# A graph-attention layer and an eight-expert layer on eight cores: filler products, a power and two remainders moved, one unit gated from PSUM, a sum by accumulated transposes

## The chip, the cores and the metric

The kernel runs on the 8 cores of one Trainium2 chip. Each core has its own instruction queues for TensorE (PE; its weight loads are listed as PEld), VectorE (DVE), ScalarE (ACT), GpSimd (POOL) and SyncE (SP, which here issues the DMAs). An engine works off its own list in order; semaphores order the engines among each other. The metric is the device time in microseconds (us) of the slowest core, lower is better. The cores exchange nothing: core c computes 128 of the 1024 nodes, for all 8 batches.

## What is computed

```python
x = x + gnn(layernorm(x), adj, W, a)      # x: (8, 1024, 128), adj: (8, 1024, 1024)
x = x + ffn(layernorm(x), Wr, br, W1, ..., Wo, bo)

def gnn(x, adj, W, a):
    h = einsum('bnd,od->bno', x, W)
    e = (h @ a_left)[:, :, None] + (h @ a_right)[:, None, :]
    e = where(e > 0, e, 0.2 * e)
    alpha = softmax(where(adj == 0, -1e9, e), axis=-1)
    return einsum('bij,bjd->bid', alpha, h)

def ffn(x, ...):                          # 8 experts, every token goes through all of them
    w = softmax(mean(x, axis=0) @ Wr + br)      # routing, from the mean over the batches
    h = relu(bn1(einsum('bfd,edh->bfeh', x, W1) + b1))
    h = relu(bn2(einsum('bfeh,ehk->bfek', h, W2) + b2))
    y = einsum('bfeh,ehd->bfed', h, Wo) + bo
    return einsum('bfed,fe->bfd', y, w)
```

The kernel returns the last sum, with the nodes along one axis and the features along the partitions.

## The kernel before

**Front: attention, 8 batches.** For batch b, DVE takes the statistics of all 1024 nodes (`batch_stats`, four instructions L645) and their products with one vector (`node_sums`, eight products L651 whose two operands lie in SBUF, and one more in `own_sum`). POOL makes the variance (`variance`, L352), its power -1/2 (`rstd`, L362), the scaled node scores (`node_scores`, L370, and `own_score`, L377) and multiplies the nodes with their scales into `xs` (`scaled`, L384). PE spreads the scores over rows of PSUM and adds the mask (`row_scores`, L908 and L912), ACT forms the slope's part (`rising`, L487), DVE the scores and their maximum (`scores`, L674), ACT the exponentials; PE transposes them, ACT copies them back (`probsT`, L469), PE multiplies with `xs` (`attend`, L950) and projects (`project`, L958), DVE adds the residual (`residual`, L684). The lists of the engines are software-pipelined by hand: DVE works two batches ahead with statistics and products, POOL one batch ahead with `xs`. In DVE's list the scores of batch s are followed by the statistics and products of batch s + 2.

POOL's list begins with two small powers for the batch norms. The first, for layer 2, is needed at once by PE (`second_scales`); the second, for layer 1 (L425, the root of the first layer's scales), is used only behind `weights_lo(0)`, near the end of the front.

`keep_warm(n)` (L928) is n products of the identity with itself, two passes each, whose result nobody reads. They stand in PE's list where it would otherwise idle.

**The sum over tokens.** The routing needs the mean over batches of the normalised nodes, transposed. `sum_tokens` (L984, L987) adds three parts in PSUM by products with the identity; ACT copies the sum (`meanT`), PE multiplies with Wr, DVE and ACT make the softmax, and PE spreads the routing over 8 rows of tiles by transposes (L1128), which ACT copies to `route_b`.

**Back: experts.** The 8 experts times two halves of the tokens are 16 units k. Unit k is `layer1(k)` (three passes of 512 columns, L1000 to L1002: high part times high part, low times high, high times low), `relu1` on ACT (`a1`), `layer2(k)` (from unit 4 on the same three passes, L1022 to L1025), a gate on DVE (`gate`, L734: adds the shift, cuts at zero, multiplies with the routing; `a2_g`), and `layer3(k)` (L1036 to L1039). Each three-pass product needs its operand in two parts: the high part is a rounded copy (ACT, `round_a1` and `round_gated`, L469), the low part the difference, made by DVE (`remainder1`, L757, for layer 2; `remainder2`, L765, for layer 3), and the third pass of a product waits for it. POOL makes the low parts of the weights (`weights_lo`, `second_weights_lo` L406, Wo's L462).

For k < EARLY the gate reads `a2` in SBUF, which ACT's `relu2` (L534) filled, since the routing isn't there yet; later units are gated from PSUM directly. With a gate from PSUM, the layer 2 of unit k + 2, which takes the same bank, waits for the gate and not for the relu.

PE's list has one slot for each tick: `layer1(tick)`, then `layer3` of the unit three behind (two of them in some early ticks), then `layer2(tick - 1)`. ACT's list per tick is `relu1(tick)`, `round_a1(tick)` and `round_gated` of the units that `cast_in(tick)` names (one unit, tick - 2, from tick 11 on); before the change the roundings of gated units stand last up to tick 10 and first after it. DVE's list of gates and remainders is written out up to unit 7 and looped behind it.

## Time and profile before

| | us |
|---|---|
| median of the two runs shown | 97.47 (97.16 and 97.78) |
| profiled execution, device time | 97.07 |
| its span on the slowest core (core 5) | 95.2 |
| spans of the 8 cores | 94.8 to 95.2 (cores 2, 3, 4 and 5: 95.2) |
| busy on core 5: PE, DVE, ACT, POOL | 86.6, 77.9, 74.3, 54.5 |

The span runs from the first to the last instruction; the device time holds 1.9 us around it. The rows further down come from the same execution, on core 5 if no other core is named. A time at the head of a row counts from the start of the span. "Granted clock" is the share of TensorE's full clock (2.4 GHz) that the chip let through; the lower level is half of it.

### The profile page before, as it was taken

How to read it: one execution, taken by the hardware profiler on the slowest of the kernel's cores; microseconds unless marked ns; L12 is line 12 of the kernel's file. 1: busy time of each engine (PE TensorE's matmuls, PEld its weight loads, DVE VectorE, ACT ScalarE, POOL GpSimd, SP SyncE). 2: the span in 40 equal slices, each digit the busy share in tenths (PEclk: the TensorE clock that was granted, in tenths of full speed). 3: DMA queues.
4: the chain of work that ended last, by engine and by line, in shares of the span. 5: the costliest groups of instructions: out<-in, count | busy, mean ns of one | idle time of the engine just before them, and what ended most of it. 6: DMA issues, size and time to landing. Idle time of an engine off the chain costs nothing.

```text
span 95.2 us, 1850 instructions; the slowest of 8 cores (94.8 to 95.2 us)
## 1 busy us (share of the span) xinstructions
PE 86.6 (91%) x526; PEld 71.9 (76%) x526; DVE 77.9 (82%) x289; ACT 74.3 (78%) x132; POOL 54.5 (57%) x76
## 2 busy tenths in 40 slices
PE   3964799798999999999999999999999999999980
PEld 3953599797988979999688957787566788587760
DVE  0179979999999999999569433499999987999990
ACT  5024787999998999999988968899988685999400
POOL 4078999998899999989998886700700000000000
PEclk9999958999999999999999999999999999999999
DMA  2998999998999891000000000000000000000023
GB/s 21 274 251 291 334 330 284 286 268 282 330 335 280 291 344 59 7 0 0 0 0 0 7 0 0 0 0 0 0 0 0 7 0 0 7 0 0 0 110 110
DMA packets 3322, 10.73 MB, mean 113 GB/s; under 512 B 368, under 2 KB 624, under 8 KB 3312
## 3 DMA queue, kind: packets, MB, share of 16 engines
q1 hardware_dynamic: 3312, 10.62, 36.3%
q8 instruction: 4, 0.07, 0.3%
q14 instruction: 6, 0.05, 0.2%
HBM read 10.09 MB, written 0.52 MB: 111 GB/s over the span
## 4 chain that ended last, share of the span: by engine, by line
PE 36%; DVE 31%; ACT 12%; DMA 8%; issue 8%; SPq 1%; DVEq 0%; ACTq 0%
DMA adj_t<-adj 8%; DVE a_g L734 6%; PE bank L950 6%; DVE y_out L651 5%; DVE score L674 5%; DVE n_stats L645 4%; ACT slope_part L487 4%; PE bank L928 3%; PE bank L1017 3%; DVE a_lo L765 2%; PE bank L1039 2%; PE bank L1000 2%; PE bank L1002 2%; PE bank L1001 2%; ACT probsT L469 2%
## 5 line engine op out<-in xcount | busy, mean ns | idle before, releaser
L950 PE MATMUL bank<-probsT,xs 128*128 128x128 f32 x128 | 16.1, 279 | 1.3 <-ACT probsT L469 1.3
L950 PEld LDWEIGHTS bank<-probsT,xs 128*128 128x128 f32 x128 | 15.0, 192 | 2.1 <-issue 1.6
L384 POOL TENSOR_TENSOR xs<-front_sb,n_rstd 128x1024 f32<-128x1024 f32 x8 | 15.6, 1959 | 0.0
L651 DVE CUSTOM_DVE_ANT_0 y_out<-front_sb,wr_b 128x128 f32<-128x128 f32 x64 | 14.8, 285 | 0.0
L362 POOL TENSOR_TENSOR n_rstd<-n_var,minus_half 128x8 f32<-128x8 f32 x8 | 14.0, 1753 | 0.7
L527 ACT ACTIVATE a<-bank,bn_t,bn_s 128x512 f32<-128x512 f32 x16 | 12.3, 771 | 2.0 <-PE bank L1002 1.9
L645 DVE BATCH_NORM_STATS2 n_stats<-front_sb 128x6 f32<-128x256 f32 x32 | 11.6, 409 | 0.7 <-DMA front_sb<-x_pairs 0.7
L908 PE MATMUL bank<-ident,r_kept 128*128 128x128 f32 x64 | 9.7, 277 | 1.5 <-POOL r_kept L370 1.5
L487 ACT ACTIVATE slope_part<-bank,l_col 128x512 f32<-128x512 f32 x16 | 10.2, 690 | 0.8 <-PE bank L912 0.6
L477 ACT ACTIVATE mask<-adj_t,big 128x1024 bf16<-128x1024 int32 (+1 forms) x9 | 9.5, 1061 | 1.5 <-DMA adj_t<-adj 1.5
L674 DVE CUSTOM_DVE_ANT_0 score<-bank,slope_part 128x1024 f32<-128x1024 f32 x8 | 9.7, 1213 | 0.5 <-ACT slope_part L487 0.5
L496 ACT ACTIVATE probs<-score,neg_max 128x1024 f32<-128x1024 f32 x8 | 9.2, 1150 | 1.1 <-DVE neg_max L674 1.1
L908 PEld LDWEIGHTS bank<-ident,r_kept 128*128 128x128 f32 x64 | 7.9, 142 | 2.3 <-POOL r_kept L370 1.7
L469 ACT ACTIVATE a_hi<-a_g 128x512 fp32r<-128x512 f32 x12 | 7.4, 627 | 2.2 <-DVE a_g L734 1.8
L765 DVE TENSOR_TENSOR a_lo<-a_g,a_hi 128x512 fp32r<-128x512 f32 x12 | 8.1, 685 | 0.9 <-ACT a_hi L469 0.7
L469 ACT ACTIVATE probsT<-bank 128x512 f32<-128x512 f32 x16 | 8.7, 604 | 0.0
L928 PE MATMUL bank<-ident 128*128 128x128 f32 x32 | 7.2, 410 | 1.6 <-POOL ident L347 1.6
L937 PE MATMUL bank<-ident,probs 128*128 128x128 f32 x64 | 8.3, 273 | 0.0
L928 PEld LDWEIGHTS bank<-ident 128*128 128x128 f32 x32 | 6.8, 317 | 1.6 <-POOL ident L347 1.6
L757 DVE TENSOR_TENSOR a_lo<-a,a_hi 128x512 fp32r<-128x512 f32 x11 | 7.6, 689 | 0.5 <-ACT a_hi L469 0.4
L1000 PE MATMUL bank<-xT_hi,w_hi 128*128 128x512 f32 x16 | 7.7, 481 | 0.0
L937 PEld LDWEIGHTS bank<-ident,probs 128*128 128x128 f32 x64 | 7.3, 141 | 0.1
(137 smaller groups left out, 198.8 us busy)
## 6 DMA issues: line engine op xcount, KB each, us to landing
adj_t<-adj SPq DMA_DIRECT2D x8, 512.0 KB, 7.8
front_sb<-x_pairs SPq DMA_DIRECT2D x7, 512.0 KB, 10.2
w_raw<-weights SPq DMA_DIRECT2D x3, 512.0 KB, 8.0
front_sb<-front SPq DMA_DIRECT2D x1, 384.0 KB, 3.8
front_sb<-x_pairs SPq DMA_DIRECT2D x1, 256.0 KB, 5.1
out_T<-y_out SPq DMA_DIRECT2D x1, 256.0 KB, 2.1
out_T<-y_out SPq DMA_DIRECT2D x2, 128.0 KB, 1.9
```

The costliest lines, as they stand in the source:

```text
L362: tt(n_rstd[:, b % 3], n_var[:, b % 2], minus_half[:, 0:T], ALU.pow).then_inc(n_rstd_ready, 1)
L384: tt(xs[:, b % XS_SLOTS].rearrange("p (t e) d -> p t e d", e=2), pair_view(x_t[:, b % X_SLOTS]), n_rstd[:, b % 3].rearrange("p (t e) -> p ...
L469: return nc.scalar.activation(dst, src, ACT.Copy)
L487: nc.scalar.activation(slope_part[:, b % 2, half(h)], rb[:, half(h)], ACT.Relu, bias=l_col[:, b % 2:b % 2 + 1], scale=1.0 / KEEP).then_inc ...
L527: nc.scalar.activation(a1[:, k % A1_SLOTS], bank[:, k % 2], ACT.Relu, bias=bn_t[:, e:e + 1], scale=bn_s[:, e:e + 1]).then_inc(a1_ready, 1)
L645: last = v.bn_stats(n_stats[:, b % 2, t], x_t[:, b % X_SLOTS, t * 2 * D:(t + 1) * 2 * D])
L651: return v.tensor_tensor_reduce(products, pair_view(x_t[:, b % X_SLOTS])[:, t // 2, t % 2], weights, 1.0, 0.0, ALU.mult, ALU.add, out)
L674: v.tensor_tensor_reduce(score[:, b % 2], rb, slope_part[:, b % 2], -(1.0 - SLOPE), 3e38, ALU.add, ALU.min, neg_max[:, b % 2:b % 2 + 1]).t ...
L908: mm(rb[:, t * P:(t + 1) * P], r_kept[:, b % 2, t:t + 1].to_broadcast([P, P]), ident[:], start=(t % 4 == 0), stop=False, is_transpose=True)
L928: mm(bank[:, 5, 0:P], ident[:], ident[:], start=True, stop=True)
L937: last = nc.tensor.transpose(bank[:, 2 + h, t * P:(t + 1) * P], probs[:, b % 2, q * P:(q + 1) * P], ident[:])
L950: last = mm(attT_ps, xs[:, b % XS_SLOTS, t], probsT[:, b % 2, t * P:(t + 1) * P], start=(t == 0), stop=(t == T - 1))
```

## The change

Five things change. (1) POOL's power for layer 1's scales goes from ahead of `rstd(1)` to behind `scaled(0)`. (2) Filler products: 5 instead of 1 behind `second_scales`, 10 instead of 7 behind `row_scores(0)`, and 3 new ones behind the first `transpose_probs`; they write other columns of their bank. (3) `sum_tokens` accumulates transposes (one pass each) instead of products (two passes). (4) W2's second low part is made ahead of Wo's on POOL, and no longer waits for `gate(3)`. (5) EARLY is 5 instead of 6, so unit 5 has no `relu2` and is gated from PSUM; its gate stands ahead of `remainder1(7)`; the rounding of gated units stands last in every tick on ACT; and DVE's list from unit 8 on is written anew, as is one wait that `round_a1(6)` needs.

```diff
--- before.py
+++ after.py
@@ -28,7 +28,7 @@
 XS_SLOTS = 3
 G_SLOTS = 4
 A1_SLOTS = 4
-EARLY = 6
+EARLY = 5
 
 def gat_moe(nc, front, x_pairs, adj, weights, out):
 
@@ -128,7 +128,7 @@
         route_b = sb("route_b", [P, E, P])
         yc_T = sb("yc_T", [P, P])
         a1 = sb("a1", [P, A1_SLOTS, HALF])
-        a2 = x_t[:, 2:2 + EARLY // 2].rearrange("p s (h n) -> p (s h) n", n=HALF)
+        a2 = x_t[:, 2:2 + (EARLY + 1) // 2].rearrange("p s (h n) -> p (s h) n", n=HALF)
         a2_g = sb("a2_g", [P, G_SLOTS, HALF])
         a2_hi = sb("a2_hi", [P, G_SLOTS, HALF], F32R)
         a2_lo = sb("a2_lo", [P, G_SLOTS, HALF], F32R)
@@ -422,11 +422,11 @@
             rstd(0)
             node_scores(0)
             own_score(0)
-            tt(bn_s[:, 0:E], bn_t[:, 0:E], minus_half[:, 0:E], ALU.pow).then_inc(bn_step, 1)
             rstd(1)
             node_scores(1)
             own_score(1)
             scaled(0)
+            tt(bn_s[:, 0:E], bn_t[:, 0:E], minus_half[:, 0:E], ALU.pow).then_inc(bn_step, 1)
             for b in range(2, B + 1):
                 if b < B:
                     rstd(b)
@@ -459,9 +459,8 @@
             tt(shift_T[:], shift_T[:], bo_T, ALU.add).then_inc(shift_T_ready, 1)
             pool.wait_ge(wo_hi_ready, 1)
             await_xn2(pool, B - 1)
+            second_weights_lo(1)
             tt(wo_lo[:], w_raw[:, 2], wo_hi[:].bitcast(F32), ALU.subtract).then_inc(wo_lo_ready, 1)
-            pool.wait_ge(gate_ready, 4)
-            second_weights_lo(1)
 
         @block.scalar
         def _(act):
@@ -543,6 +542,8 @@
                 act.wait_ge(a1_ready, k + 1)
                 if j >= 2:
                     act.wait_ge(z2_ready, SPLIT2[j - 2] + 1)
+                if j == 2:
+                    act.wait_ge(a1_lo_ready, 2)
                 copy(a1_hi[:, j % 2], a1[:, k % A1_SLOTS]).then_inc(a1_hi_ready, 1)
 
             def round_gated(k):
@@ -611,17 +612,11 @@
             copy(route_b[:, 4:8].rearrange("p e f -> p (e f)"), bank[:, 5]).then_inc(rtb_ready, 1)
             relu2(4)
             for tick in range(6, UNITS):
-                if tick > 10:
-                    for k in cast_in(tick):
-                        round_gated(k)
                 relu1(tick)
-                if tick == 6:
-                    relu2(5)
                 if tick in SPLIT2:
                     round_a1(tick)
-                if tick <= 10:
-                    for k in cast_in(tick):
-                        round_gated(k)
+                for k in cast_in(tick):
+                    round_gated(k)
                 if tick == 8:
                     act.wait_ge(shift_psum, 1)
                     copy(shift[:], shift_ps).then_inc(shift_ready, 1)
@@ -870,8 +865,8 @@
             gate(4)
             remainder2(2)
             remainder2(3)
+            gate(5)
             remainder1(7)
-            gate(5)
             gate(6)
             remainder2(4)
             remainder2(5)
@@ -880,13 +875,15 @@
             remainder2(6)
             remainder1(9)
             remainder2(7)
-            for k in range(8, LAST - 1):
-                gate(k)
-                if k == 8:
-                    remainder1(10)
-                if k >= 10:
-                    remainder1(k + 1)
-                remainder2(k)
+            gate(8)
+            remainder1(10)
+            remainder2(8)
+            gate(9)
+            for k in range(11, LAST):
+                remainder1(k)
+                remainder2(k - 2)
+                gate(k - 1)
+            remainder2(LAST - 2)
             gate(LAST - 1)
             output(0, y_ready)
             last_gate()
@@ -925,7 +922,7 @@
 
             def keep_warm(n):
                 for _ in range(n):
-                    mm(bank[:, 5, 0:P], ident[:], ident[:], start=True, stop=True)
+                    mm(bank[:, 5, P:2 * P], ident[:], ident[:], start=True, stop=True)
 
             def transpose_probs(b):
                 pe.wait_ge(p_ready, b + 1)
@@ -981,10 +978,10 @@
 
                 pe.wait_ge(x1_ready, B)
                 pe.wait_ge(xsum_ready, B - 3)
-                mm(meanT_ps, xn2_sum[:], ident[:], start=True, stop=False)
+                mm(meanT_ps, xn2_sum[:], ident[:], start=True, stop=False, is_transpose=True)
                 for b in (B - 2, B - 1):
                     await_xn2(pe, b)
-                    last = mm(meanT_ps, xn2[:, b], ident[:], start=False, stop=(b == B - 1))
+                    last = mm(meanT_ps, xn2[:, b], ident[:], start=False, stop=(b == B - 1), is_transpose=True)
                 last.then_inc(meanT_psum, 1)
 
             def layer1(k):
@@ -1085,10 +1082,10 @@
             nc.tensor.transpose(bank[:, 4, 0:D], Wc[:], ident[:])
             mm(bank[:, 4, D:2 * D], a_cols[:, 0:1].to_broadcast([P, P]), Wc[:], start=True, stop=True).then_inc(Wc_psum, 1)
             second_scales()
-            keep_warm(1)
+            keep_warm(5)
 
             row_scores(0)
-            keep_warm(7)
+            keep_warm(10)
             for s in range(B):
                 if s + 1 < B:
                     row_scores(s + 1)
@@ -1097,6 +1094,8 @@
                 if s >= 1:
                     project(s - 1)
                 transpose_probs(s)
+                if s == 0:
+                    keep_warm(3)
                 if s in (4, 6):
                     tokens((s - 4) // 2)
                 if 2 <= s <= B // 2 + 1:
```

In the following rows names carry the number of their buffer group (a1 is layer 2's operand, a2_g the gated one); line numbers are those of each kernel.

POOL's list from the scores of batch 0 to the variance of batch 2, before:

```order
L370 TENSOR_TENSOR r_kept<-r_raw,n_rstd 128x8
L377 TENSOR_TENSOR l_col<-l_raw,n_rstd 128x1
L425 TENSOR_TENSOR bn_s<-bn_t,minus_half 128x8
L352 TENSOR_SCALAR n_var<-n_stats 128x8
L362 TENSOR_TENSOR n_rstd<-n_var,minus_half 128x8
L370 TENSOR_TENSOR r_kept<-r_raw,n_rstd 128x8
L377 TENSOR_TENSOR l_col<-l_raw,n_rstd 128x1
L384 TENSOR_TENSOR xs<-front_sb,n_rstd 128x1024
L352 TENSOR_SCALAR n_var<-n_stats 128x8
```

and now:

```order
L370 TENSOR_TENSOR r_kept<-r_raw,n_rstd 128x8
L377 TENSOR_TENSOR l_col<-l_raw,n_rstd 128x1
L352 TENSOR_SCALAR n_var<-n_stats 128x8
L362 TENSOR_TENSOR n_rstd<-n_var,minus_half 128x8
L370 TENSOR_TENSOR r_kept<-r_raw,n_rstd 128x8
L377 TENSOR_TENSOR l_col<-l_raw,n_rstd 128x1
L384 TENSOR_TENSOR xs<-front_sb,n_rstd 128x1024
L429 TENSOR_TENSOR bn_s<-bn_t,minus_half 128x8
L352 TENSOR_SCALAR n_var<-n_stats 128x8
```

The power (bn_s) stood ahead of the variance and power of batch 1 and now stands behind the multiply into xs, ahead of the variance of batch 2.

DVE's list from the gate of unit 8 on (a1_lo is remainder1, a2_lo remainder2, a2_g a gate), before: gate 8, remainder1(10), remainder2(8), gate 9, remainder2(9), gate 10, remainder1(11), remainder2(10), gate 11.

```order
L734 SCALAR_TENSOR_TENSOR a2_g<-bank,neg_t2,route_b 128x512
L757 TENSOR_TENSOR a1_lo<-a1,a1_hi 128x512
L765 TENSOR_TENSOR a2_lo<-a2_g,a2_hi 128x512
L734 SCALAR_TENSOR_TENSOR a2_g<-bank,neg_t2,route_b 128x512
L765 TENSOR_TENSOR a2_lo<-a2_g,a2_hi 128x512
L734 SCALAR_TENSOR_TENSOR a2_g<-bank,neg_t2,route_b 128x512
L757 TENSOR_TENSOR a1_lo<-a1,a1_hi 128x512
L765 TENSOR_TENSOR a2_lo<-a2_g,a2_hi 128x512
L734 SCALAR_TENSOR_TENSOR a2_g<-bank,neg_t2,route_b 128x512
```

and now: gate 8, remainder1(10), remainder2(8), gate 9, remainder1(11), remainder2(9), gate 10, remainder1(12), remainder2(10).

```order
L729 SCALAR_TENSOR_TENSOR a2_g<-bank,neg_t2,route_b 128x512
L752 TENSOR_TENSOR a1_lo<-a1,a1_hi 128x512
L760 TENSOR_TENSOR a2_lo<-a2_g,a2_hi 128x512
L729 SCALAR_TENSOR_TENSOR a2_g<-bank,neg_t2,route_b 128x512
L752 TENSOR_TENSOR a1_lo<-a1,a1_hi 128x512
L760 TENSOR_TENSOR a2_lo<-a2_g,a2_hi 128x512
L729 SCALAR_TENSOR_TENSOR a2_g<-bank,neg_t2,route_b 128x512
L752 TENSOR_TENSOR a1_lo<-a1,a1_hi 128x512
L760 TENSOR_TENSOR a2_lo<-a2_g,a2_hi 128x512
```

Remainder1(11) has moved ahead of remainder2(9) and gate 10, and remainder1(12) ahead of remainder2(10): counted from remainder1, gates and remainder2 stand one unit later.

ACT's list from the rounding of unit 8's gated values on (a2_hi is round_gated, a1 is relu1, a1_hi is round_a1; units 8, then 9 and 11, then 10 and 12), before:

```order
L469 ACTIVATE a2_hi<-a2_g 128x512
L469 ACTIVATE yc_T<-bank 128x128
L469 ACTIVATE a2_hi<-a2_g 128x512
L527 ACTIVATE a1<-bank,bn_t,bn_s 128x512
L469 ACTIVATE a1_hi<-a1 128x512
L469 ACTIVATE a2_hi<-a2_g 128x512
L527 ACTIVATE a1<-bank,bn_t,bn_s 128x512
```

and now:

```order
L468 ACTIVATE a2_hi<-a2_g 128x512
L468 ACTIVATE yc_T<-bank 128x128
L526 ACTIVATE a1<-bank,bn_t,bn_s 128x512
L468 ACTIVATE a1_hi<-a1 128x512
L468 ACTIVATE a2_hi<-a2_g 128x512
L526 ACTIVATE a1<-bank,bn_t,bn_s 128x512
L468 ACTIVATE a1_hi<-a1 128x512
L468 ACTIVATE a2_hi<-a2_g 128x512
```

The rounding of a gated unit stood ahead of the tick's relu1 and now stands behind its round_a1.

## Rows read from the trace of the kernel before

**Rows 1.** Windows, core 5: us; busy PE, PEld, DVE, ACT, POOL; clock; DMA, GB/s.

```profile
8.00:9.60 1.60, 0.14 (x2) 0.00 (x0) 1.60 (x12) 0.60 (x2) 1.52 (x3) 1.00 0.93 338
...
11.70:15.20 3.50, 3.50 (x18) 3.47 (x18) 3.01 (x12) 3.23 (x5) 3.42 (x4) 0.51 1.03 325
...
18.00:40.00 22.00, 21.43 (x181) 20.07 (x181) 21.79 (x118) 21.31 (x38) 20.48 (x28) 1.00 0.81 253
```

**Rows 2.** Chain of waits, core 5: start us, us, engine and line.

```profile
22.40 1.14 DVE score L674
...
47.87 2.02 PE bank L950 x16
```

**Rows 3.** Timeline of DVE, core 5: start us, us, engine, line, instruction.

```profile
8.98 1.39 DVE L645 BATCH_NORM_STATS2 n_stats<-front_sb 128x6 f32<-128x256 f32 x4
...
15.23 0.54 DVE L651 CUSTOM_DVE_ANT_0 y_out<-front_sb,wr_b 128x128 f32<-128x128 f32 x1
...
19.92 0.27 DVE L651 CUSTOM_DVE_ANT_0 y_out<-front_sb,wr_b 128x128 f32<-128x128 f32 x1
```

**Rows 4.** Timeline of POOL, core 5.

```profile
9.66 1.64 POOL L425 TENSOR_TENSOR bn_s<-bn_t,minus_half 128x8 f32<-128x8 f32 x1
...
11.26 0.22 POOL L352 TENSOR_SCALAR n_var<-n_stats 128x8 f32<-128x8 f32 x1
...
13.72 1.90 POOL L384 TENSOR_TENSOR xs<-front_sb,n_rstd 128x1024 f32<-128x1024 f32 x1
...
18.06 1.90 POOL L384 TENSOR_TENSOR xs<-front_sb,n_rstd 128x1024 f32<-128x1024 f32 x1
```

**Rows 5.** Timeline of POOL and DVE, core 2.

```profile
13.70 1.91 POOL L384 TENSOR_TENSOR xs<-front_sb,n_rstd 128x1024 f32<-128x1024 f32 x1
...
14.76 1.00 DVE L651 CUSTOM_DVE_ANT_0 y_out<-front_sb,wr_b 128x128 f32<-128x128 f32 x1
```

**Rows 6.** Timeline of PE, core 5: third-layer passes, layer1(11), the last third pass.

```profile
69.56 0.40 PE L1037 MATMUL bank<-a_hi,wo_lo 128*128 128x512 f32 x1
...
69.92 0.50 PE L1039 MATMUL bank<-a_lo,wo_hi 128*128 128x512 f32 x1
...
72.32 0.39 PE L1036 MATMUL bank<-a_hi,wo_hi 128*128 128x512 f32 x1
...
72.55 0.40 PE L1037 MATMUL bank<-a_hi,wo_lo 128*128 128x512 f32 x1
...
73.05 0.50 PE L1039 MATMUL bank<-a_lo,wo_hi 128*128 128x512 f32 x1
...
78.14 0.40 PE L1000 MATMUL bank<-xT_hi,w_hi 128*128 128x512 f32 x1
...
89.52 0.39 PE L1039 MATMUL bank<-a_lo,wo_hi 128*128 128x512 f32 x1
```

**Rows 7.** Timeline of PE, core 0: the seven filler products.

```profile
11.18 1.72 PE L928 MATMUL bank<-ident 128*128 128x128 f32 x14
```

**Rows 8.** Timeline of ACT and PE, core 5: relu2 and the routing's transposes.

```profile
58.99 0.69 ACT L534 ACTIVATE front_sb<-bank,bn_t 128x512 f32<-128x512 f32 x1 [0.43 <-PE bank L1017]
...
62.20 1.09 PE L1128 MATMUL bank<-ident,route 128*128 128x128 f32 x8
```

**Rows 9.** Timeline of POOL and DVE, core 5: W2's low part and gate(4).

```profile
67.04 1.67 POOL L406 TENSOR_TENSOR w_lo<-w_raw,w_hi 128x512 fp32r<-128x512 f32 x1 [5.72 <-DVE a_g L734]
...
67.48 1.78 DVE L734 SCALAR_TENSOR_TENSOR a_g<-front_sb,neg_t,route_b 128x512 f32<-128x512 f32 x1
```

**Rows 10.** Timeline of PE, ACT and DVE, core 5: unit 10.

```profile
75.83 0.39 PE L1002 MATMUL bank<-xT_lo,w_hi 128*128 128x512 f32 x1
...
76.26 0.78 ACT L527 ACTIVATE a<-bank,bn_t,bn_s 128x512 f32<-128x512 f32 x1 [0.74 <-PE bank L1002]
...
77.08 0.63 ACT L469 ACTIVATE a_hi<-a 128x512 fp32r<-128x512 f32 x1
...
78.35 0.69 DVE L765 TENSOR_TENSOR a_lo<-a_g,a_hi 128x512 fp32r<-128x512 f32 x1
```

## Prediction

> **What bounds the kernel now.** I read the granted clock by stretch first, then the chain of waits, then the engines' timelines where the edits lie. Between 18 and 40 us the clock is full and every engine over 90% busy; between 11.7 and 15.2 us the profiled core 5 runs at 0.51 of it, the lower level, after a stretch in which PE had been busy 0.14 us in 1.6 [rows 1]. The chain shows who sets the end: VectorE (DVE) from the scores of batch 2 on [rows 2], then ScalarE (ACT), and from 47.87 us PE with hardly a break to the last products [rows 2]. So an edit ahead of 40 us is worth what it does to DVE's list, and one behind 48 us what it does to PE's stalls.
>
> Two stalls tell most. First, DVE's first product of node_sums(2) took 0.54 us, the first one of node_sums(3) 0.27 [rows 3]; POOL's multiply xs(0) ran until 13.72 + 1.90 = 15.62 [rows 4], and the product ended 0.15 later. Core 2 repeats it at another size: 1.00 us, ended at 15.76, POOL's multiply at 15.61 [rows 5]. So a DVE product, which has two operands in SBUF, waits for the end of POOL's multiply. Second, PE's third pass of a third-layer product waits for DVE's remainder: 0.36 and 0.50 us after the pass ahead, where passes otherwise follow at 0.23 (72.32 to 72.55), and the pass that waited runs 0.50 instead of 0.39 [rows 6].
>
> **The change part by part.**
>
> *First root.* POOL's power for layer 1's scales, 1.64 us, stands ahead of variance(1) [rows 4] and goes behind xs(0). POOL is not earlier by 1.64, since variance(1) waits for n_stats(1), which DVE finishes at 8.98 + 1.39 = 10.37 [rows 3]. I add 0.1 for the handover: variance(1) at 10.47 instead of 11.26, xs(0) with the same list between at 12.93 instead of 13.72, ended 14.83. The power then takes POOL to 14.83 + 1.60 = 16.43. Before, variance(2) followed xs(0), at about 15.6; so POOL is 0.8 late from there, and xs(1) runs from 18.06 + 0.8 = 18.86 to 20.76. What late scores of batch 2 cost PE I count as nothing: row_scores(2) waits for score(1) too, as late as r_kept(2).
> On DVE the first product at 15.23 is now free: 0.54 - 0.27 = 0.27 won. But then node_sums(3) arrives at 19.92 - 0.27 = 19.65 and finds xs(1) on until 20.76. By the two stalls its first product ends 0.15 later, at 20.91; before it ended at 19.92 + 0.27 = 20.19 [rows 3]. DVE is 0.72 late, and all behind hangs on DVE until 40 us: **+0.7 us**. Bounds: -0.27 if nothing stalls at batch 3, +1.1 if the 0.27 doesn't come either.
>
> The Trainium skill (SBUF — State Buffer, "Who interferes with whom") says the same of instructions with two SBUF inputs: the pair of ports is held for a whole instruction. Were it only shared, products and multiply at half speed, the 0.7 would shrink to about 0, as half of the 1.1 us overlap would be work done; core 2's 1.00 us for one product speaks against that.
>
> *Filled gaps.* 4 + 3 + 3 more filler products of two passes. At full clock 14 passes take 1.72 us on core 0 [rows 7], so 8 passes are 1.0 and 6 are 0.7. The first lie in the 1.6 us idle stretch [rows 1], the second end about when score(0) releases row_scores(1), the third lie beside ACT's copy of probsT. Cost 0. What they can give: core 5's lost clock; but the other cores that show 95.2 us have none in this stretch, so the slowest core gains at most a few tenths. I take 0.
>
> *Sum over tokens.* Three products of two passes become three of one: 3 x 0.12 (1.72 / 14 [rows 7]) = 0.4 us less on PE. But ACT copies meanT only behind the relu2 that begins at 58.99, when the products before the sum are done, and the routing that hangs on the copy releases PE at 62.20 [rows 8]: 0.4 us more of waiting there. I take 0 (bounds 0 and -0.4).
>
> *W2's remainders.* The POOL instruction of 67.04 us goes ahead of Wo's. It stood beside gate(4), which took 1.78 us; ended 69.26 against POOL's 68.71 [rows 9]. Without it DVE is not held from 67.48 to 68.71, at most 1.2 us; I take 1.0. Wo's remainders end some 1.3 us later, long ahead of their first use. *Unit 5 from PSUM* takes a relu2 of 0.69 us [rows 8] off ACT, and puts gate(5) ahead of remainder1(7). Both together clear the two stalls of rows 6: (0.36 - 0.23) + (0.50 - 0.23) = 0.40, and 0.1 for the restart of each: 0.6 us earlier at layer1(11). What is late next there is PE itself.
>
> *The list of units 9 to 14.* Here ACT rounds gate(t-2) behind relu1(t) and round_a1(t), not ahead of them, and DVE takes remainder1(t), then remainder2(t-2), then gate(t-1); before, remainder2 was one unit further on. Let T be the start of layer1(t). Its third pass starts at T + 0.46; relu1 0.43 later (75.83 to 76.26), round_a1 0.82 later, and remainder2, with remainder1 ahead of it, 1.27 later (77.08 to 78.35) [rows 10]: T + 2.98. It lasts 0.69, and I give PE 0.05 to follow: T + 3.7. That pass belongs to the next unit's slot, in which PE would reach it at nine passes of 0.23 plus five: 2.07 + 1.15 = 3.2. So PE waits 0.5 us; with four passes still to come, layer1(t+2) starts at T + 4.7 (a restart's 0.1 counted), not 4.14. A stretched slot hides the next one's wait, so the loss comes every second unit: T11 to T13 to T15, 9.4 us. At the end gate 13 is rounded behind relu1(15), at T15 + 1.71; the rounding runs 0.63, remainder2(13) 0.69, with 0.05 behind each: third pass at T15 + 3.1. Together 12.5 us from layer1(11) to that pass; before it was 89.52 - 78.14 = 11.38 [rows 6]. Loss 1.1, less the 0.6 won ahead: +0.5. DVE's 1.0 us could bring layer1(11) forward by as much, not 0.6: then +0.1. I take **+0.3** between them.
>
> Sum: profiled execution 97.07 us (span 95.2 and 1.9 around it) + 0.7 + 0.3 = **98.1 us**. The runs shown, 97.16 and 97.78, lie 0.1 to 0.7 above it; the range's upper end takes that in.
>
> **Rivals.**
> A. DVE does not stall at batch 3 (POOL less late, or the ports shared): 97.07 + 0.3 = 97.4. Against it stand both stalls; for it, that the 0.8 lateness is worked out, not seen.
> B. The units' list doesn't stall PE, since ACT and DVE start each unit ahead of what I chained from one unit's rows: then the 0.6 stays, and the wait inside 78.14 to 89.52 (11.38 for 47 passes of 0.23 = 10.8) goes too: -1.1, so 97.07 + 0.7 - 1.1 = 96.7. With A as well 96.0: faster than before. For B: ACT loses a whole relu2 and idles less. It decides from remainder2 ending half a microsecond sooner after layer1 than rows 10 make it.
> C. The lower clock stays on a core at 11.7 us. At half the clock the six more passes take twice 0.7, 1.4 us, and row_scores(1) comes that late; it lies beside the 0.7 of POOL's lateness: 98.1 + 1.4 - 0.7 = 98.8. For it: the idle time until 9.6 us is only half filled.
>
> **How the numbers follow.** Forecast 0.45, A 0.15, B 0.17, A and B 0.08, C 0.09, others 0.06. The range leaves out most of A with B and some of the others: 96.2 (just above 96.0) to 98.9 (C, or the forecast on a run that lies 0.7 higher). A measurement of this kernel tells about 2% from no change, 1.9 us: faster is below 95.5 us, beyond A and B together: 0.03. Slower is above 99.4: the upper edge of C and unforeseen waits, 0.04. Within: 0.93.
>
> **What would show it.** Right: on DVE a product of over 1 us at the head of node_sums(3) near 20 us and none at node_sums(2); score(2) about 0.7 us later than before against the same core; no POOL instruction beside gate(4); no waits at the first third-layer products; then waits of half a microsecond before third passes in units 9, 11 and 13, on a_lo. PE waiting longer ahead of the routing transposes. Wrong: node_sums(3) at its usual 0.27 (A), or remainder2 ending ahead of PE throughout (B); a granted clock under 1.00 near 12 us (C).

## The result and the profile after

The change made the kernel slower: 99.93 us (median of 11 runs) against 97.99 (10 runs of the kernel before beside it), a ratio of 1.025, 95% interval 1.021 to 1.030. The ratio, here and in the table below, leaves out slow runs, in which cores of a die show a lower granted clock and the time is some per cent longer; so it says 2.5 us where the medians of all runs differ by 1.9. Forecast were 98.1, within a range of 96.2 to 98.9.

The profiled execution after had three cores with late transfers and longer spans (99.1 to 100.8 us: cores 1 and 6, whose first mask came at 11.67 and 11.55 us, and core 7, which waited 3.16 us for its statistics' input). Rows of after are therefore of core 2 (span 97.7 us; before 95.2), beside the same core before. Its first mask came at 10.54 us, before at 9.53; by the marks below its front is as long as that of core 5 (16.36 us), whose mask came at 9.97. Five marks cut the span into stretches: the starts of DVE's statistics of batch 0's second half, of the scores of batch 2, of relu1(4) and of relu1(5), and the end of the last addition. Timelines of DVE and ACT, before:

```profile
6.37 0.43 DVE L645 BATCH_NORM_STATS2 n_stats<-front_sb 128x6 f32<-128x256 f32 x1 [1.19 <-DMA front_sb<-x_pairs]
22.10 1.21 DVE L674 CUSTOM_DVE_ANT_0 score<-bank,slope_part 128x1024 f32<-128x1024 f32 x1
60.36 0.78 ACT L527 ACTIVATE a<-bank,bn_t,bn_s 128x512 f32<-128x512 f32 x1 [0.31 <-PE bank L1002]
62.14 0.78 ACT L527 ACTIVATE a<-bank,bn_t,bn_s 128x512 f32<-128x512 f32 x1
92.02 0.79 DVE L783 TENSOR_TENSOR y_out<-bank,y_out 128x256 f32<-128x256 f32 x2
```

And after:

```profile
6.41 0.43 DVE L640 BATCH_NORM_STATS2 n_stats<-front_sb 128x6 f32<-128x256 f32 x1 [0.70 <-DMA front_sb<-x_pairs]
22.80 1.21 DVE L669 CUSTOM_DVE_ANT_0 score<-bank,slope_part 128x1024 f32<-128x1024 f32 x1
60.69 0.78 ACT L526 ACTIVATE a<-bank,bn_t,bn_s 128x512 f32<-128x512 f32 x1
63.82 0.77 ACT L526 ACTIVATE a<-bank,bn_t,bn_s 128x512 f32<-128x512 f32 x1
94.60 0.79 DVE L778 TENSOR_TENSOR y_out<-bank,y_out 128x256 f32<-128x256 f32 x2 [0.17 <-PE bank L1055]
```

From mark to mark: front 15.73 to 16.39 (+0.66), to relu1(4) 38.26 to 37.89 (-0.37), to relu1(5) 1.78 to 3.13 (+1.35), to the end 30.67 to 31.57 (+0.90); together +2.54 us.

**Front.** The timelines of POOL and DVE answer to [rows 3 to 5]:

```profile
12.91 1.90 POOL L384 TENSOR_TENSOR xs<-front_sb,n_rstd 128x1024 f32<-128x1024 f32 x1
14.77 1.64 POOL L429 TENSOR_TENSOR bn_s<-bn_t,minus_half 128x8 f32<-128x8 f32 x1
...
18.86 1.90 POOL L384 TENSOR_TENSOR xs<-front_sb,n_rstd 128x1024 f32<-128x1024 f32 x1
...
15.65 0.27 DVE L646 CUSTOM_DVE_ANT_0 y_out<-front_sb,wr_b 128x128 f32<-128x128 f32 x1
...
20.07 0.83 DVE L646 CUSTOM_DVE_ANT_0 y_out<-front_sb,wr_b 128x128 f32<-128x128 f32 x1
```

The product at the head of node_sums(2) is free (0.27), though POOL's power runs beside it; that of node_sums(3) is held and ends at 20.07 + 0.83 = 20.90, 0.14 behind POOL's xs(1). On core 5, whose DVE comes there sooner, it takes 1.26, from 19.53 to 20.79.

**Routing.** Here the time was lost that the prediction had not counted. Timelines of DVE, POOL, ACT and PE, after:

```profile
61.13 0.16 DVE L851 TENSOR_REDUCE logit_max<-logits 128x1 f32<-128x8 f32 x1
61.33 1.68 DVE L853 TENSOR_SCALAR logit_off<-logits,logit_max 128x8 f32<-128x8 f32 x1
...
59.37 1.28 POOL L406 TENSOR_TENSOR w_lo<-w_raw,w_hi 128x512 fp32r<-128x512 f32 x1 [0.60 <-issue]
60.61 2.37 POOL L463 TENSOR_TENSOR wo_lo<-w_raw,wo_hi 128x1024 fp32r<-128x1024 f32 x1
...
63.04 0.21 ACT L606 ACTIVATE route_e<-logit_off 128x8 f32<-128x8 f32 x1 [1.57 <-DVE logit_off L853]
...
63.86 1.09 PE L1127 MATMUL bank<-ident,route 128*128 128x128 f32 x8 [1.43 <-DVE route L857]
```

`logit_off` subtracts a maximum from eight columns and took 1.68 us. It ends at 63.01, POOL's Wo remainder at 62.98. The exponential waits for it, and PE 1.43 us for the routing. The same two instructions before, core 2:

```profile
58.72 2.37 POOL L462 TENSOR_TENSOR wo_lo<-w_raw,wo_hi 128x1024 fp32r<-128x1024 f32 x1 [0.60 <-DVE xn L708]
...
60.88 0.24 DVE L858 TENSOR_SCALAR logit_off<-logits,logit_max 128x8 f32<-128x8 f32 x1
```

POOL ended at 61.09 and `logit_off` at 61.12. It was not visibly held (`route`, with nothing beside it, takes 0.23), but a remainder that ends any later pushes it.

**Units.** Timelines of PE, ACT and DVE, after, answering to [rows 6] and [rows 9]: second and third passes of the two third-layer products that stalled before, then layer1(11), unit 9's third-layer product behind layer1(12), and the last third pass; ACT's rounding and DVE's remainder2 of unit 9; gate(4):

```profile
71.23 0.39 PE L1034 MATMUL bank<-a_hi,wo_lo 128*128 128x512 f32 x1
71.46 0.40 PE L1036 MATMUL bank<-a_lo,wo_hi 128*128 128x512 f32 x1
...
74.00 0.40 PE L1034 MATMUL bank<-a_hi,wo_lo 128*128 128x512 f32 x1
74.24 0.40 PE L1036 MATMUL bank<-a_lo,wo_hi 128*128 128x512 f32 x1
...
79.24 0.40 PE L997 MATMUL bank<-xT_hi,w_hi 128*128 128x512 f32 x1
...
81.78 0.40 PE L999 MATMUL bank<-xT_lo,w_hi 128*128 128x512 f32 x1
82.23 0.47 PE L1033 MATMUL bank<-a_hi,wo_hi 128*128 128x512 f32 x1
82.55 0.40 PE L1034 MATMUL bank<-a_hi,wo_lo 128*128 128x512 f32 x1
82.95 0.50 PE L1036 MATMUL bank<-a_lo,wo_hi 128*128 128x512 f32 x1
...
91.83 0.50 PE L1036 MATMUL bank<-a_lo,wo_hi 128*128 128x512 f32 x1
...
81.48 0.61 ACT L468 ACTIVATE a_hi<-a_g 128x512 fp32r<-128x512 f32 x1
...
82.21 0.68 DVE L760 TENSOR_TENSOR a_lo<-a_g,a_hi 128x512 fp32r<-128x512 f32 x1
...
69.09 0.74 DVE L729 SCALAR_TENSOR_TENSOR a_g<-front_sb,neg_t,route_b 128x512 f32<-128x512 f32 x1
```

Gate(4) takes 0.74 us instead of the 1.78 of [rows 9], and the two products run without a stall (71.23 to 71.46, 74.00 to 74.24), so the stalls of [rows 6] are gone. From layer1(11), 79.24, to the last third pass, 91.83, it takes 12.59 us against 11.38 before [rows 6] (11.41 on core 2). Unit 9 waits twice: its first pass follows 0.45 us behind the pass ahead (it needs ACT's rounding, which ends at 82.09), its third 0.40 (remainder2 ends at 82.89), where passes otherwise follow at 0.23.

### The profile page after: what moved, and what is told of

It is laid out like the page before. It is cut to its first block, busy times and chain, and to the rows that moved or that the text cites. A ratio compares the mean times of both kernels' runs of the same rounds, so it can differ in the third digit from the quotient of the medians.

```text
span 100.8 us, 1882 instructions; the slowest of 8 cores (97.6 to 100.8 us)
## 1 busy us (share of the span) xinstructions
PE 89.3 (89%) x543; PEld 73.5 (73%) x543; DVE 77.9 (77%) x289; ACT 73.9 (73%) x131; POOL 54.0 (54%) x76
## 4 chain that ended last, share of the span: by engine, by line
PE 44%; DVE 22%; DMA 14%; ACT 10%; issue 5%; SPq 2%; DVEq 0%; ACTq 0%
DMA front_sb<-x_pairs 14%; PE bank L947 6%; DVE y_out L646 5%; DVE score L669 4%; DVE n_stats L640 4%; PE bank L997 3%; PE bank L999 3%; PE bank L998 3%; PE bank L1033 3%; PE bank L1036 3%; PE bank L1014 3%; PE bank L905 2%; ACT slope_part L486 2%; PE bank L1034 2%; PE bank L1022 2%
## 5 line engine op out<-in xcount | busy, mean ns | idle before, releaser
L384 POOL TENSOR_TENSOR xs<-front_sb,n_rstd 128x1024 f32<-128x1024 f32 x8 | 15.7, 1963 | 0.0
L925 PE MATMUL bank<-ident 128*128 128x128 f32 x52 | 8.1, 319 | 1.6 <-POOL ident L347 1.6
L925 PEld LDWEIGHTS bank<-ident 128*128 128x128 f32 x52 | 7.8, 234 | 1.6 <-POOL ident L347 1.6
L934 PE MATMUL bank<-ident,probs 128*128 128x128 f32 x64 | 8.9, 285 | 0.0
L934 PEld LDWEIGHTS bank<-ident,probs 128*128 128x128 f32 x64 | 8.0, 150 | 0.1
L729 DVE SCALAR_TENSOR_TENSOR a_g<-bank,neg_t,route_b 128x512 f32<-128x512 f32 x10 | 7.4, 745 | 0.0
```

The costliest lines, as they stand in the source:

```text
L384: tt(xs[:, b % XS_SLOTS].rearrange("p (t e) d -> p t e d", e=2), pair_view(x_t[:, b % X_SLOTS]), n_rstd[:, b % 3].rearrange("p (t e) -> p ...
L925: mm(bank[:, 5, P:2 * P], ident[:], ident[:], start=True, stop=True)
L934: last = nc.tensor.transpose(bank[:, 2 + h, t * P:(t + 1) * P], probs[:, b % 2, q * P:(q + 1) * P], ident[:])
```

## The experiments

Each run was cut by the same five marks, on a core whose first blocks had landed in time (for the changed kernel core 2, as said above). The ratio is to the kernel before on the same chip.

| run | ratio, 95% interval | front | to relu1(4) | to relu1(5) | to the end | sum |
|---|---|---|---|---|---|---|
| before (core 2) | | 15.73 | 38.26 | 1.78 | 30.67 | 86.44 |
| after (core 2) | 1.025 (1.021 to 1.030) | 16.39 | 37.89 | 3.13 | 31.57 | 88.98 |
| u_w2 (core 2) | 1.014 (1.010 to 1.019) | 16.40 | 37.89 | 1.91 | 32.20 | 88.40 |
| u_root (core 5) | 1.035 (1.026 to 1.045) | 15.73 | 37.88 | 3.14 | 31.57 | 88.32 |
| u_list (core 2) | 1.009 (1.005 to 1.014) | 16.41 | 37.89 | 3.13 | 30.32 | 87.75 |
| p_logits (core 3) | 1.017 (1.010 to 1.023) | 16.47 | 37.88 | 1.78 | 32.24 | 88.37 |
| u_three (core 2) | 0.999 (0.996 to 1.002) | 15.76 | 37.91 | 1.91 | 30.90 | 86.48 |
| b_w2 (core 2) | 1.007 (1.004 to 1.010) | 15.75 | 38.24 | 2.80 | 30.30 | 87.09 |
| b_root (core 0) | 1.004 (1.001 to 1.007) | 16.34 | 38.23 | 1.77 | 30.68 | 87.02 |
| b_fill (core 2) | 1.001 (0.997 to 1.004) | 15.75 | 38.27 | 1.78 | 30.66 | 86.46 |
| b_list (core 2) | 1.015 (1.010 to 1.021) | 15.73 | 38.23 | 1.78 | 32.09 | 87.83 |
| c_dve (core 2) | 0.996 (0.992 to 1.001) | 15.73 | 38.18 | 2.02 | 30.25 | 86.18 |
| c_all (core 2) | 0.994 (0.991 to 0.998) | 15.51 | 38.20 | 1.77 | 30.14 | 85.62 |
| c_early (core 3) | 0.994 (0.990 to 0.997) | 15.73 | 37.92 | 1.77 | 30.27 | 85.69 |

The theory: front 0.65, `logit_off` held behind POOL some 1.2, the list of units 0.7 net of what its head wins. The rivals are named with each run.

**u_w2**, the changed kernel with POOL's remainders in the old order:

```diff
-            second_weights_lo(1)
             tt(wo_lo[:], w_raw[:, 2], wo_hi[:].bitcast(F32), ALU.subtract).then_inc(wo_lo_ready, 1)
+            pool.wait_ge(gate_ready, 4)
+            second_weights_lo(1)
```

> The changed kernel with one part undone: POOL's two last remainders in the old order (Wo's first, then, behind gate(3), W2's second). My theory: the 2.5 us between the two kernels are 0.65 of the front, 1.16 of the routing (logit_off on DVE held for as long as POOL's Wo remainder runs beside it) and 0.7 net of the list of units. Then logit_off is back at about 0.25 us, PE's routing transposes start 1.1 us earlier than in the changed kernel, gate(4) is held again (1.8 us), and the time is 1.4 to 1.9 us above the kernel before. Rival (the routing is late because of the sum over tokens or of ACT's order): the routing stays as late as in the changed kernel, 2.5 us or more above before.

The wait at relu1(5) went from 3.13 to 1.91. `logit_off` took 0.46, not 0.25: counted from the scores of batch 2 it starts 0.26 earlier than in the kernel before (38.52 us behind them, before 38.78) and again ends with POOL's Wo remainder (59.13 + 2.38 = 61.51; 61.07 + 0.46 = 61.53). Gate(4) is held again for 1.78 us, 0.63 in the last stretch. So moving the remainders loses 1.22 and wins 0.63. The time is 1.4 us (1.0 to 1.8) above the kernel before, the low end of what was expected.

**p_logits**, the changed kernel with eight columns elsewhere:

```diff
-        logits = sb("logits", [P, E])
...
+        logits = bank[:, 5, 3 * P + E:3 * P + 2 * E]
...
```

> The changed kernel with nothing moved; only the eight logits lie in PSUM instead of SBUF. My theory (DVE's tensor_scalar from SBUF to SBUF waits for the end of POOL's two-operand instruction): logit_off takes about 0.25 us although POOL's Wo remainder runs beside it as before; the next tensor_scalar from SBUF to SBUF (route) is then the one that waits for POOL's end, so that the routing transposes start only about 0.6 us earlier than in the changed kernel: 1.9 us above the kernel before. Rival (any small DVE instruction there is late, whatever it reads): logit_off still takes about 1.7 us, 2.5 us above before.

Timelines of POOL and DVE of this run, core 2:

```profile
60.28 2.37 POOL L463 TENSOR_TENSOR wo_lo<-w_raw,wo_hi 128x1024 fp32r<-128x1024 f32 x1
...
60.99 0.23 DVE L853 TENSOR_SCALAR logit_off<-bank,logit_max 128x8 f32<-128x8 f32 x1
...
61.79 0.88 DVE L857 TENSOR_SCALAR route<-route_e,route_rcp 128x8 f32<-128x8 f32 x1
```

With its source in PSUM `logit_off` takes 0.23 beside the running POOL instruction. The next `tensor_scalar` from SBUF to SBUF, `route`, is held in its stead until 62.67, POOL's end being 62.65. The hold is thus a matter of where the operands lie, not of the place in the list. It depends on the kind of instruction too: the reciprocal between the two (128x1, 0.16) and, in the changed kernel, `logit_max` (a reduction, 0.16) read SBUF beside the same remainder and are not held. The sum is 0.61 below after, as expected; in time the run is 1.7 us (1.0 to 2.3) above the kernel before.

`logit_off` reads two operands from SBUF (the logits and their maximum), as the held products do. That a hold needs two is ruled out by the kernel before, where DVE rounds weights with one source; whether `logit_off`'s second operand plays a part no run separates. Timelines of DVE and POOL, before, core 2:

```profile
44.38 1.19 DVE L740 CAST w_hi<-w_raw 128x1024 fp32r<-128x1024 f32 x1
...
53.21 0.68 DVE L744 CAST wo_hi<-w_raw 128x1024 fp32r<-128x1024 f32 x1
...
43.12 4.22 POOL L384 TENSOR_TENSOR xs<-front_sb,n_rstd 128x1024 f32<-128x1024 f32 x2
```

The first of the two roundings began while POOL's multiply ran and took 1.19 us, against 0.68 for the second, of the same shape, which began ahead of POOL's instruction. POOL's next multiply then took 2.35 instead of 1.90. The Trainium skill (VectorE: DVE Perf Modes, "What auto-detection actually checks") ties the mode that takes both port pairs to one source and a destination in SBUF; that fits 1.68 from SBUF, 0.23 from PSUM and the rounding's 1.19 with one source in SBUF; the mode itself is not seen.

**u_root**, the changed kernel with POOL's power back ahead of rstd(1):

```diff
+            tt(bn_s[:, 0:E], bn_t[:, 0:E], minus_half[:, 0:E], ALU.pow).then_inc(bn_step, 1)
             rstd(1)
             node_scores(1)
             own_score(1)
             scaled(0)
-            tt(bn_s[:, 0:E], bn_t[:, 0:E], minus_half[:, 0:E], ALU.pow).then_inc(bn_step, 1)
```

> The changed kernel with POOL's power put back ahead of rstd(1). My theory: the first product of node_sums(3) is back at about 0.27 us, xs(1) starts near 18.1 us instead of 18.9, the scores of batch 2 and all behind come 0.65 us earlier, and the time is 1.85 us above the kernel before. Rival (the front is late because of the added filler products): it stays 2.5 us above before, with score(2) as late as in the changed kernel.

Its trace and its time disagree. On four cores the front took 15.7 to 15.8 us, as in the kernel before; on core 5 the first product of node_sums(3) was back at 0.27. On the other four the front took 16.2 to 16.5: there blocks of the adjacency or of batch 2 landed late (ACT's first mask on core 2 waited 1.70 us for its transfer and began at 10.48; before, at 9.53). The time came out above the changed kernel's: 3.4 us (2.5 to 4.4) over the kernel before, from only two runs that enter the ratio. In these two the cores at a granted clock of 0.99 or more have a median span of 97.3 us, in the changed kernel 97.7; the longer time lies in part with the other cores (98.5 and 98.9 at 0.98). What slowed those isn't seen, so the part was tried alone on the kernel before, as **b_root**:

```diff
-            tt(bn_s[:, 0:E], bn_t[:, 0:E], minus_half[:, 0:E], ALU.pow).then_inc(bn_step, 1)
             rstd(1)
             node_scores(1)
             own_score(1)
             scaled(0)
+            tt(bn_s[:, 0:E], bn_t[:, 0:E], minus_half[:, 0:E], ALU.pow).then_inc(bn_step, 1)
```

> The kernel before with POOL's power alone moved behind xs(0). My theory: from the statistics of batch 0's second half on DVE to the scores of batch 2 it takes 0.65 us more (16.4 instead of 15.75 us), the first product of node_sums(3) takes over 1 us, and nothing behind gives it back: 0.65 us above the kernel before. Rival (the time of the run with the power put back, which came out above the changed kernel's, is to be believed, and the power is better behind xs(0)): no loss, or a gain of up to 1 us.

The front takes 16.34 on core 0, 16.3 to 16.5 on seven cores; the first product of node_sums(3) is held on every core, for 0.42 to 1.76 us. The time is 0.4 us longer (0.1 to 0.6), which the stretch's 0.61 just fits. The rival falls.

**u_list**, the changed kernel with the old order from unit 8 on, on ACT (the rounding of gated units first from tick 11) and on DVE:

```diff
...
-            for k in range(11, LAST):
-                remainder1(k)
-                remainder2(k - 2)
-                gate(k - 1)
-            remainder2(LAST - 2)
+            for k in range(8, LAST - 1):
+                gate(k)
...
+                remainder2(k)
```

> The changed kernel with ACT's and DVE's lists from unit 8 on in the old order (unit 5 still gated from PSUM, its gate still ahead of remainder1(7)). My theory: the old order of the tail doesn't stall PE, so from layer1(11) to the last third pass it takes 11.4 us instead of 12.6, and the time is 1.3 us above the kernel before. Rival (the loss in the units comes from gating unit 5 from PSUM): it stays at 12.6 us and 2.5 us above before.

The last stretch is 1.25 shorter, the sum 1.23. From layer1(11) to the last third pass it takes 11.43 us (79.05 to 90.48): the tail's loss is the order, not unit 5. Which of the two lists does it, ACT's or DVE's, no run separates. In time it is 0.9 us (0.5 to 1.3) above the kernel before, where 1.3 was expected.

**b_list**, the kernel before with the whole units' part alone (EARLY, gate(5), both lists; nothing on POOL or in the front):

```diff
-EARLY = 6
+EARLY = 5
...
+            gate(5)
             remainder1(7)
-            gate(5)
...
```

> The kernel before with the units' part alone: unit 5 gated from PSUM, its gate ahead of remainder1(7), and the new order of ACT's and DVE's lists. My theory: gate(4) is still held by POOL, PE waits half a microsecond in units 9, 11 and 13, so that from relu1(5) to the end it takes 32.2 us instead of 30.65: 1.5 us above the kernel before. Rival (the prediction's sum: 0.6 us won at the first third-layer products, 1.1 lost behind): 0.5 us above.

+1.42 in the last stretch, +1.5 us in time: with gate(4) still held, the list wins nothing at its head.

**b_w2**, the kernel before with the remainders moved alone:

```diff
+            second_weights_lo(1)
             tt(wo_lo[:], w_raw[:, 2], wo_hi[:].bitcast(F32), ALU.subtract).then_inc(wo_lo_ready, 1)
-            pool.wait_ge(gate_ready, 4)
-            second_weights_lo(1)
```

> The kernel before with one part of the change alone: W2's second low part ahead of Wo's on POOL, without the wait for gate(3). My theory: logit_off on DVE takes about 1.5 us instead of 0.25, the routing transposes come 1.2 us later, gate(4) is not held (0.7 instead of 1.8 us), and the two nearly cancel: 0.2 to 0.7 us above the kernel before. Rival (what the prediction took: a gain on DVE at no price): the routing transposes start where they did and the time is 0.4 to 1.0 us below before.

`logit_off` takes 1.47, gate(4) 0.74. Relu1(5) is 1.02 later, the last stretch 0.37 shorter: +0.65, measured +0.7 us (0.4 to 1.0). Counted from the scores of batch 2, the routing's transposes come 1.21 us later (41.08 us behind them, before 39.87). What the prediction took for a gain is a loss by itself.

**b_fill**, the kernel before with the filler alone:

```diff
...
-            keep_warm(1)
+            keep_warm(5)
...
-            keep_warm(7)
+            keep_warm(10)
...
+                if s == 0:
+                    keep_warm(3)
```

> The kernel before with the filler products alone. My theory: nothing on the path, 0.0 us within 0.3; the stretch to the scores of batch 2 stays at 15.75 us on a core whose transfers land in time. Rival (ten products behind row_scores(0) hold up row_scores(1)): 0.3 to 0.7 us above before, with that stretch longer on every core.

No change in any stretch and 0.1 us in time (-0.3 to 0.4).

**u_three**, the edits of u_w2, u_root and u_list together:

```diff
+            pool.wait_ge(gate_ready, 4)
+            second_weights_lo(1)
...
             scaled(0)
-            tt(bn_s[:, 0:E], bn_t[:, 0:E], minus_half[:, 0:E], ALU.pow).then_inc(bn_step, 1)
...
```

> The changed kernel with three parts undone together: the order of POOL's last remainders, the place of its power, and ACT's and DVE's lists from unit 8 on. What stays is the filler, the sum over tokens by transposes and unit 5 gated from PSUM. My theory: these three parts carry all of the loss; added up from the first runs the rest comes to 0.0 to 0.2 us off the kernel before, either way. Rival (the parts that stay cost something too, the filler above all): 0.5 us or more above before.

-0.1 us (-0.4 to 0.2): the three parts carry the whole loss, within that interval.

**c_dve**, u_three with W2's second low part made by DVE:

```diff
+                v.tensor_tensor(w2_lo[:, cols], w_raw[:, 1, cols], w2_hi[:, cols].bitcast(F32), ALU.subtract).then_inc(w2_lo_first_ready, 1)
...
             x1_variance(3)
+            first_weights_lo()
```

> As the run with three parts undone, but W2's second low part is made by DVE itself, behind the variance of the last pair of batches, where DVE waits 0.8 us for POOL's small power. My theory: neither logit_off nor gate(4) meets a large POOL instruction then; from relu1(5) to relu1(11) it takes 17.5 us as in the run with the old lists, not 18.2, and the time is 0.5 to 0.8 us below the kernel before. Rival (DVE's 0.7 us there delay the normalisation of the last two batches): the sum over tokens is later by 0.3 us or more and the gain halves.

Behind relu1(5) it came out as expected (79.72 - 62.19 = 17.53 us to relu1(11); the last stretch 30.25). The rest did not, and the rival was near: DVE's subtraction holds POOL's small power, behind which the normalisation waits. Timelines of DVE and POOL, core 2:

```profile
56.93 0.68 DVE L744 TENSOR_TENSOR w_lo<-w_raw,w_hi 128x512 fp32r<-128x512 f32 x1
...
57.09 1.09 POOL L403 TENSOR_TENSOR x_rstd<-x_var,minus_half 128x2 f32<-128x2 f32 x1 [0.56 <-DVE x_var L693]
```

That power takes 0.71 elsewhere. Relu1(4) comes 0.27 later than in u_three, and `logit_off` takes 0.69: it is still held by POOL's Wo remainder (58.97 + 2.38 = 61.35; 60.68 + 0.69 = 61.37). In time the run is 0.4 us below the kernel before, with an interval from 0.8 below to 0.1 above.

**c_all**, c_dve with the logits in PSUM and the power in halves:

```diff
+            tt(bn_s[:, 0:4], bn_t[:, 0:4], minus_half[:, 0:4], ALU.pow).then_inc(bn_step, 1)
             rstd(0)
...
-            tt(bn_s[:, 0:E], bn_t[:, 0:E], minus_half[:, 0:E], ALU.pow).then_inc(bn_step, 1)
+            tt(bn_s[:, 4:8], bn_t[:, 4:8], minus_half[:, 4:8], ALU.pow).then_inc(bn_step, 1)
             rstd(1)
```

> As the run with W2's second low part on DVE, with the logits in PSUM and POOL's power for layer 1 in two halves of four columns: one ahead of rstd(0), where POOL waits for the statistics, one ahead of rstd(1). My theory: xs(0) starts 0.6 us earlier than in the kernel before and ends ahead of DVE's products, xs(1) too, so the scores of batch 2 come 0.3 to 0.6 us earlier; and the routing 0.2 us earlier. 1.0 to 1.5 us below the kernel before. Rival (the first half of the power delays the variance of batch 0 and thereby the first row of scores): 0.3 us or less is won over the other run.

-0.5 us (-0.2 to -0.9), half of what was expected. A half of the power takes 1.01 us, not half of 1.64, and delays the variance of batch 0, as the rival had it: the front wins 0.2 at best. `logit_off` takes 0.23 and is no longer held.

**c_early**, u_three with the logits in PSUM and W2's low parts shared out so that DVE subtracts where it waits 2.2 us for the last projection:

```diff
             last_weights_hi()
+            half_weights_lo()
...
             weights_lo(1)
-            second_weights_lo(0)
+            second_weights_lo(1)
...
-            pool.wait_ge(gate_ready, 4)
-            second_weights_lo(1)
```

> As the run with three parts undone, with W2's low parts shared out anew (DVE makes the part of experts 4 to 7 in its idle stretch ahead of the last residual, POOL the other where it made the first) and the logits in PSUM. My theory: no large POOL instruction stands beside logit_off or gate(4), and DVE's own 0.7 us lie in a wait of 2.2 us; from the scores of batch 2 to the end 69.8 us instead of 70.7, 0.8 us below the kernel before. Rival (DVE's subtraction is held by POOL's remainders of W1 and W2 and reaches into the last residual): the normalisation of the last batches is 0.5 us or more later and the gain is gone.

From the scores of batch 2 to the end it takes 69.96 us (69.8 expected, 70.71 before), and the sum is 85.69, 0.75 below before. In time it is 0.6 us (0.3 to 0.9) below the kernel before, the fastest here with c_all. Timelines of DVE and POOL, core 3:

```profile
54.16 0.70 DVE L744 TENSOR_TENSOR w_lo<-w_raw,w_hi 128x512 fp32r<-128x512 f32 x1 [0.16 <-ACT w_hi L468]
...
60.81 0.23 DVE L863 TENSOR_SCALAR logit_off<-bank,logit_max 128x8 f32<-128x8 f32 x1
...
67.12 0.75 DVE L733 SCALAR_TENSOR_TENSOR a_g<-front_sb,neg_t,route_b 128x512 f32<-128x512 f32 x1
...
54.27 1.72 POOL L411 TENSOR_TENSOR w_lo<-w_raw,w_hi 128x512 fp32r<-128x512 f32 x1
```

Neither `logit_off` nor gate(4) is held; POOL's remainder of W1 is (1.72 instead of 1.27), but POOL had 0.56 us of idle time behind its remainders in the kernel before.

## Why the prediction was wrong

- **First root: right.** +0.7 forecast; the scores of batch 2 came 22.80 - 22.10 = 0.70 later on core 2, 0.66 from mark to mark. The held product ended at 20.90 there and at 20.79 on core 5, for which 20.91 was forecast. On core 5 itself the scores came only 0.36 later (22.32 to 22.68): its front before, partly at the lower clock, was already 15.94 us long.
- **Filled gaps: right.** 0 forecast, 0.1 (-0.3 to 0.4) in b_fill, where no core fell to the lower clock ahead of 90 us. Rival C's lower clock did appear in the profiled execution of the changed kernel, on cores 1 and 6 with their late masks (0.84 and 0.64 from 11.5 to 15 us). It isn't what the result shows: in the runs behind the ratio the cores at a granted clock of 0.99 or more alone have a median span of 97.7 us, against 95.2 at most in the profile before.
- **W2's remainders: the step that failed.** It says of Wo's remainders that they "end some 1.3 us later, long ahead of their first use", and looks no further. It asked who uses the result; it did not ask what runs beside the instruction in its new place, though it had just worked out of [rows 9] what running beside POOL costs. So it put at nothing a term of 1.2 us. The place was `logit_off`: b_w2 shows 1.02 us lost up to relu1(5) by this edit alone (1.21 up to the routing's transposes), u_w2 1.22 within the change, and p_logits shows by what.
- **Unit 5 and the first stalls: right in size.** PE's routing transposes come 63.86 - 61.97 = 1.89 later, layer1(11) only 79.24 - 77.95 = 1.29 (61.97 and 77.95 are their starts before, on core 2): 0.60 won, as forecast. The credit goes to the freed gate(4), not to unit 5. From the routing's transposes to layer1(11) it takes 15.38 us after and 15.98 before; b_w2, which frees gate(4) and gates unit 5 from SBUF, takes 15.42, u_three, with gate(4) held and unit 5 gated from PSUM, 16.02.
- **The list of units: right in its working, too low in what was taken.** From layer1(11) to layer1(13) 4.74 (4.7 forecast), 12.59 in all (12.5). Unit 9's third pass starts 3.71 behind layer1(11), as forecast, though about half of its wait is for ACT's rounding, ahead of the first pass, which the prediction did not count. Worked out were +0.5; the +0.3 taken leaned towards a further gain from DVE that didn't appear. Measured: 1.2 lost, 0.6 won.
- **Sum over tokens: mis-sized, within its bounds.** Taken 0, bounds 0 and -0.4; relu1(4) comes 0.35 sooner in every kernel that has it and leaves the stretch alone. The prediction had ACT's copy hide all of it; in u_three the logits are 0.22 us sooner (38.16 us behind the scores of batch 2, before 38.38). That this was lost is due to `logit_off`, which then only waits longer for POOL. With the logits in PSUM (c_early) the routing's transposes come 0.21 us sooner than before (39.66 us behind the scores of batch 2, before 39.87).

So +0.70 front, +1.19 up to the routing, -0.60 to layer1(11), +1.18 from there, and 0.11 behind the last third pass: +2.58 at the last addition on core 2, where +1.0 was forecast. Of the 1.58 between them the missing term makes 1.2, the leaning in the list of units 0.3 and the end 0.1. With that term the forecast would have been 99.3; that the profiled execution before (97.07) lies below the median of its runs accounts for some of the rest to 99.93.

## What to carry to other kernels

Before an instruction is moved on GpSimd, list what VectorE does beside its new place, down to instructions of eight columns: what two engines share is paid for by the neighbour, not by the user of the result. A small instruction that ends within 0.03 us of a large one on the other engine, as `logit_off` did before, has no slack: if the large one ends later, it moves too. Where a small chain of VectorE can't be moved out of the way, an operand in PSUM takes that instruction out; the next one that still reads SBUF may then be held in its stead, as `route` was.

## What the runs showed of the hardware

- The hold works both ways and by who came first: POOL's 128x2 power took 1.09 us instead of 0.71 beside a DVE subtraction that began 0.16 earlier (c_dve), POOL's 128x512 remainder 1.72 instead of 1.27 (c_early).
- Not every POOL instruction holds: beside POOL's power of 128x8 (c_all, 15.87 to 17.64 us) DVE's products with two SBUF operands kept their 0.28, and in the changed kernel the product at 15.65 us kept its 0.27 beside the power that began at 14.77.
- POOL's power takes 0.71 us for two columns, 1.01 for four (c_all) and 1.64 to 1.78 for eight.
- Filler behind a wait doesn't bridge it. In c_early core 6 had its first mask at 10.76 us (cores 1 to 5 between 8.96 and 9.62), the ten products stand behind the product that needs the mask, and the core fell to the lower level (0.51) at 11.55 us, after PE had been busy 0.86 us of 1.90. Its front took 17.18 us, and it was the slowest core. A late mask doesn't always bring this: in u_list core 7 had its first mask at 11.15 us, PE was busy 0.90 us of the same 1.90, and the granted clock stayed at 1.00. Windows of c_early, core 6 and, last, of core 1, whose mask was in time (columns as in [rows 1]):

```profile
9.60:11.50 1.90, 0.86 (x8) 0.62 (x6) 1.90 (x15) 0.74 (x2) 1.82 (x3) 1.00 1.11 349
11.50:15.00 3.50, 3.38 (x14) 2.87 (x15) 1.98 (x9) 3.02 (x5) 3.42 (x4) 0.51 0.96 296
...
11.50:15.00 3.50, 3.36 (x29) 3.01 (x28) 3.47 (x11) 3.23 (x6) 3.42 (x4) 1.00 1.03 320
```
